# Adding the expert rows of a mixture of experts in DRAM instead of with one-hot products

## The edit

Each pair's rows, scaled by their gates, are written to one of four SBUF places, and GpSimd adds them by an accumulating indirect DMA into a zeroed table in DRAM. There are two tables, for even and odd pairs, and each has 2,048 rows, one set for each expert of the pair, and 128 more for empty slots; a scatter waits until the one before it on the same table has landed. Behind the last scatter the four partial sums of every row are loaded, 256 KB a load, and added by GpSimd and VectorE to the shared expert's output, which stays in PSUM. SyncE writes zeros to the tables near the start. The weights get 15 places instead of eight, seven of them in memory that is free behind the mixer, and the loop over the pairs is written out on every engine. The one-hot matrices and products, the split into high and low parts and the loops of before go; their removed lines, which stand in the listing above, are left out below.

```diff
-HOTS = 4
+SLOTS = 15
+SETS, YS = 2, 4
...
+    c[:, C_OFF] = T * (p // CAP)
+    c[:, C_DUMP] = 2 * T + p - T - T * (p // CAP)
...
+    sum_dram = [nc.dram_tensor(f"sum_rows{n}", [2 * T + P, D], F32, kind="Internal").ap() for n in range(SETS)]
...
+        fin = [acc_sb[:, i, 0, :] for i in range(NT)]
...
+        def weights(j):
+            w = j % SLOTS
+            return ring[:, w, :, :] if w < RING else ring_late[:, w - RING, :, :]
...
+            sp.wait_ge(zeros_ready, 1)
+            for n in range(SETS):
+                rows_v = sum_dram[n][0:2 * T, :].rearrange("(p q r) d -> p q (r d)", p=P, r=4)
+                for q in range(2 * T // P // 4):
+                    sp.dma_start(rows_v[:, q, :], zeros[:]).then_inc(zeroed, 16)
+                sp.dma_start(sum_dram[n][2 * T:2 * T + P, :], zeros[:, 0:D]).then_inc(zeroed, 16)
             sp.wait_ge(proj_done, 2 * NPROJ)
-            for s in range(RING):
-                load_slot(sp, s, s)
+            for j in range(RING):
+                load_slot(sp, j)
+            sp.wait_ge(h2i_done, 2 * CI)
+            sp.wait_ge(mix_done, NT)
+            for j in range(RING, SLOTS):
+                load_slot(sp, j)
...
+            for j in range(SLOTS, PAIRS):
+                sp.wait_ge(down_done, j - SLOTS + 1)
+                load_slot(sp, j)
+            for y in range(YS):
+                sp.wait_ge(sent[y], 16 * len(range(y, PAIRS, YS)))
+            for i in range(NT):
+                for n in range(SETS):
+                    src = sum_dram[n][0:2 * T, :].rearrange("(b t) d -> t b d", b=2)[P * i:P * (i + 1), :, :]
+                    sp.dma_start(acc_sb[:, i, 2 * n:2 * n + 2, :], src).then_inc(acc_loaded[i], 16)
...
-            for j in range(PAIRS):
+            def gather(j):
                 if j >= RING:
                     pool.wait_ge(gT_done, j - RING + 1)
...
                 pool.indirect_dma_start(out=xg[:, j % RING, :], out_offset=None, in_=xf_dram,
                                         in_offset=bass.IndirectOffsetOnAxis(ap=tok_u[:, j:j + 1], axis=0))\
                     .then_inc(gathered[j % RING], 16)
+            def send(n, j):
+                pool.wait_ge(y_out_ready, n + 1)
+                if n >= SETS:
+                    pool.wait_ge(sent[(n - SETS) % YS], 16 * ((n - SETS) // YS + 1))
+                pool.indirect_dma_start(out=sum_dram[n % SETS],
+                                        out_offset=bass.IndirectOffsetOnAxis(ap=row_u[:, j:j + 1], axis=0),
+                                        in_=y_out[:, n % YS, :], in_offset=None, compute_op=ALU.add)\
+                    .then_inc(sent[n % YS], 16)
+            for j in range(RING):
+                gather(j)
+            pool.wait_ge(rows_ready, 1)
+            pool.wait_ge(zeroed, 16 * SETS * (2 * T // P // 4 + 1))
+            for j in range(PAIRS):
+                send(j, j)
+                if j + RING < PAIRS:
+                    gather(j + RING)
+            for i in range(NT):
+                pool.wait_ge(acc_loaded[i], 16 * SETS)
+                nc.gpsimd.tensor_tensor(out=acc_sb[:, i, 0:2, :], in0=acc_sb[:, i, 0:2, :], in1=acc_sb[:, i, 2:4, :], op=ALU.add)\
+                    .then_inc(acc_pair, 1)
...
+            def y_leave(j):
                 act.wait_ge(down_done, j + 1)
                 act.wait_ge(gate_ready, j + 1)
...
+                if j >= YS:
+                    act.wait_ge(sent[j % YS], 16 * (j // YS))
+                a.activation(y_out[:, j % YS, :], bank[1][:, 0:D], ACT.Copy, scale=gate_s[:, j % RING:j % RING + 1])\
+                    .then_inc(y_out_ready, 1)
+            act.wait_ge(zeroed, 16 * SETS * (2 * T // P // 4 + 1))
+            for j in range(PAIRS + 3):
+                if j < PAIRS:
+                    act.wait_ge(gT_done, j + 1)
+                    a.activation(xgT[:, j % 2, :], bank[0][:, 0:D], ACT.Copy).then_inc(gT_ready, 1)
+                if 2 <= j < PAIRS + 2:
+                    hidden_out(j - 2)
+                if j >= 3:
+                    y_leave(j - 3)
+                if j < PAIRS:
+                    act.wait_ge(up_done, j + 1)
+                    a.activation(hr[:, j % 2, :], bank[2][:, 0:EI], ACT.Relu).then_inc(relu_ready, 1)
...
+            link(v.tensor_scalar(dump[:], tokf, float(T), cst[:, C_DUMP:C_DUMP + 1], ALU.is_equal, ALU.mult))
+            v.scalar_tensor_tensor(out=row_u[:], in0=dump[:], scalar=cst[:, C_OFF:C_OFF + 1], in1=tokf,
+                                   op0=ALU.add, op1=ALU.add).then_inc(rows_ready, 1)
+            def gate_slots(j):
+                q = j % RING
+                dve.wait_ge(gathered[q], j // RING * 16 + 16)
+                v.scalar_tensor_tensor(out=gate2[:, q, :], in0=xg[:, q, D + 2 * j:D + 2 * j + 2], scalar=1.0,
+                                       in1=cst[:, C_SIDE:C_SIDE + 2], op0=ALU.mult, op1=ALU.mult,
+                                       accum_out=gate_s[:, q:q + 1]).then_inc(gate_ready, 1)
+            for j in range(PAIRS):
+                gate_slots(j)
+                dve.wait_ge(relu_ready, j + 1)
+                v.tensor_tensor(hx[:, j % 2, :], hr[:, j % 2, :], bank[2][:, 0:EI], ALU.mult).then_inc(hid_ready, 1)
+            for i in range(NT):
+                dve.wait_ge(acc_pair, i + 1)
+                ins = v.tensor_tensor(fin[i], fin[i], acc_sb[:, i, 1, :], ALU.add)
+            link(ins)
+            def finish(g):
+                dve.wait_ge(sum_done, g + 1)
+                for i in range(GT * g, GT * (g + 1)):
+                    ins = v.tensor_tensor(fin[i], total[i], fin[i], ALU.add)
+                link(ins)
+                stats(fin, g)
+            finish(0)
             for g in range(NGR):
                 if g + 1 < NGR:
-                    dve.wait_ge(sum_done, g + 2)
-                    stats(total, g + 1)
+                    finish(g + 1)
                 shift(g)
...
-                        t.matmul(total[i], hs_sb[:, m, P * i:P * (i + 1)], sd_sb[:, m, :],
-                                 start=(m == 0 and i % 2 == 0), stop=False)
+                        ins = t.matmul(total[i], hs_sb[:, m, P * i:P * (i + 1)], sd_sb[:, m, :],
+                                       start=(m == 0 and i % 2 == 0), stop=(i % 2 == 1 and m == SC - 1))
+                    if i % 2 and chunks[-1] == SC - 1:
+                        ins.then_inc(sum_done, 1)
...
+            transpose_slots(0)
+            for j in range(PAIRS):
+                if j + 1 < PAIRS:
+                    transpose_slots(j + 1)
+                up(j)
+                if j < 4:
+                    i, m = NT - 2 + j // 2, SC // 2 * (j % 2)
+                    shared_down(i, i + 1, range(m, m + SC // 2))
+                if j >= 1:
+                    turn(j - 1)
+                if j >= 2:
+                    down(j - 2)
+            turn(PAIRS - 1)
+            down(PAIRS - 2)
+            down(PAIRS - 1)
```

More of the change, by code:

```diff
@@ L66 @@
 C_SIDE = C_PAR + 2
-NCONST = C_SIDE + 2
+C_OFF = C_SIDE + 2
+C_DUMP = C_OFF + 1
+NCONST = C_DUMP + 1
 def constants():
@@ L102, in program @@
         tri_b = sb("tri_b", [P, P], BF16)
-        with nc.sbuf_tensor("cv_sb", [P, CI, T], F32) as cv_sb:
-            pass
         with nc.sbuf_tensor("cv_low", [P, CI, T], F32R) as cv_low:
             pass
-        hot = sb("hot", [P, HOTS, T], F32R)
+        cv_sb = sb("cv_sb", [P, CI, T])
         x_sb = sb("x_sb", [P, NT, D])
@@ L115, in program @@
         xT_sb = sb("xT_sb", [P, KD, T])
+        with nc.sbuf_tensor("y_out", [P, YS, D], F32) as y_out:
+            pass
         xT_low = sb("xT_low", [P, KD, T], F32R)
@@ L121, in program @@
         sz_sb = sb("sz_sb", [P, CI, T])
+        c_sb = sb("c_sb", [P, R, T])
+        with nc.sbuf_tensor("acc_sb", [P, NT, 2 * SETS, D], F32) as acc_sb:
+            pass
         b_sb = sb("b_sb", [P, R, T])
-        c_sb = sb("c_sb", [P, R, T])
         sp_sb = sb("sp_sb", [P, R, T])
@@ L126, in program @@
         da_sb = sb("da_sb", [P, R, T])
+        with nc.sbuf_tensor("ring_late", [P, SLOTS - RING, 2, 2 * D], F32) as ring_late:
+            pass
         w_high = sb("w_high", [P, KD, NPROJ * P], F32R)
@@ L174, in program @@
         b_flat = b_sb[:, :, :].rearrange("p r t -> p (r t)")
-        token_no = c_sb[:, 1, :]
         score = sp_flat[:, 0:512].rearrange("p (i e) -> p i e", e=E)
@@ L198, in program @@
         tok_u = sb("tok_u", [P, PAIRS], U32)
+        row_u = sb("row_u", [P, PAIRS], U32)
+        dump = sb("dump", [P, PAIRS])
         with nc.sbuf_tensor("conv_part", [P, 2, HT], F32) as conv_part:
             pass
-        y_parts = sb("y_parts", [P, 2, 2, D], F32R)
+        with nc.sbuf_tensor("zeros", [P, 4 * D], F32) as zeros:
+            pass
+        spare = sb("spare", [P, 4 * D])
         gate_s = sb("gate_s", [P, RING])
@@ L225, in program @@
         sd_loaded = sem("sd_loaded")
-        ring_loaded = [sem(f"ring_loaded{s}") for s in range(RING)]
+        ring_loaded = [sem(f"ring_loaded{s}") for s in range(SLOTS)]
```

(109 more changed lines are left out.)

## What the kernel has to compute

```python
idx, w = router(x)                          # 6 of 64 experts per row, with weights
slot = position of the row in its expert    # rows from position CAP = 64 on are dropped
h  = relu(xd @ w1[e].T) ** 2                # xd: the rows of expert e, 64 x 256; h: 64 x 128
yd = h @ w2[e].T                            # 64 x 256
routed = zeros((T, D)).at[tok].add(yd[e_flat, slot] * gate)
shared = relu2(x @ su.T) @ sd.T
x = x + layernorm(shared + routed)
```

## The kernel as it stood

| what | before |
|---|---|
| timed runs, median of 3 | 285.75 us (285.16 to 287.02) |
| profiled execution, span | 284.3 us |
| TensorE busy | 246.4 us (87%) |
| weight load busy | 182.6 us (64%) |
| VectorE busy | 180.0 us (63%) |
| ScalarE busy | 116.4 us (41%) |
| GpSimd busy | 89.9 us (32%) |
| one-hot products, line 1262, 480 of them, busy | 65.1 us |
| one-hot matrices on VectorE, line 996, 32 of them, busy | 24.2 us |
| GpSimd add of 128x512, line 436, mean | 1258 ns |
| DMA traffic | 29.88 MB |

### Profiler output for the unedited kernel

The page is one execution under the profiler, slowest core; times in us unless marked ns, Lnnn a source line. Parts: engine busy times, 40 slices in busy tenths (PEclk is TensorE's granted clock), DMA queues, the critical chain, the costliest instruction groups (busy, mean ns, idle before and its releaser), DMA issues.

```text
span 284.3 us, 4478 instructions
## 1 busy us (share of the span) xinstructions
PE 246.4 (87%) x1525; PEld 182.6 (64%) x1526; DVE 180.0 (63%) x482; ACT 116.4 (41%) x267; POOL 89.9 (32%) x80
## 2 busy tenths in 40 slices
PE   8289989986979767959889999999999999999850
PEld 3268856865577645424666777787777777777650
DVE  3699998798789986895933544444334444444284
ACT  3347678664325545514203333222333333323343
POOL 1589500592343340010057533333223330000013
PEclk9759999996999995968999999999999999999995
DMA  7950000019400022001024866566665664200004
GB/s 210 367 166 0 2 1 1 0 9 387 197 0 0 3 74 74 0 0 40 0 53 127 267 198 185 181 196 190 176 172 176 188 189 148 76 0 2 1 4 144
DMA packets 14641, 29.88 MB, mean 105 GB/s; under 512 B 2976, under 2 KB 8992, under 8 KB 14624
## 3 DMA queue, kind: packets, MB, share of 16 engines
q1 hardware_dynamic: 13088, 24.42, 26.1%
q0 software_dynamic: 1536, 5.24, 6.9%
HBM read 27.30 MB, written 2.36 MB: 104 GB/s over the span
## 4 chain that ended last, share of the span: by engine, by line
PE 58%; DVE 29%; ACT 5%; issue 4%; DMA 2%; SPq 1%; POOL 0%; DVEq 0%; ACTq 0%
PE bank L1262 22%; PE bank L1234 7%; PE bank L1252 7%; DVE cv_sb L754 4%; PE bank L1125 4%; PE bank L1114 3%; DVE st L674 3%; PE bank L1244 3%; PE bank L1223 3%; DVE sp_sb L774 2%; DVE nmr L690 1%; PE bank L1073 1%; DMA w_full<-in_w_in 1%; PE bank L1061 1%; DVE cv_sb L815 1%
## 5 line engine op out<-in xcount | busy, mean ns | idle before, releaser
L1262 PEld LDWEIGHTS bank<-y_parts,hot 128*128 128x128 f32 x480 | 58.9, 188 | 11.5 <-issue 11.2
L1262 PE MATMUL bank<-y_parts,hot 128*128 128x256 f32 x480 | 65.1, 288 | 0.0
L429 POOL DMA_INDIRECT sz_sb<-xf_rows,tok_u x32 | 36.4, 1138 | 69.0 <-DVE gate L991 48.5
L996 DVE TENSOR_SCALAR hot<-c_sb 128x1024 fp32r<-128x1024 f32 x32 | 24.2, 755 | 30.8 <-PE bank L1262 30.8
L642 ACT ACTIVATE sz_sb<-bank 128x128 f32<-128x128 f32 x32 | 8.9, 278 | 71.3 <-PE bank L1234 71.3
L981 DVE SCALAR_TENSOR_TENSOR y_parts<-bank,gate_s,y_parts 128x256 fp32r<-128x256 f32 x32 | 15.5, 484 | 29.0 <-ACT y_parts L630 29.0
L1061 PE MATMUL bank<-xT_high,w_high 128*128 128x512 f32 x56 | 23.7, 422 | 1.6 <-DVE xT_low L739 1.6
L1063 PE MATMUL bank<-xT_high,w_low 128*128 128x512 f32 x56 | 23.1, 413 | 0.0
L1062 PE MATMUL bank<-xT_low,w_high 128*128 128x512 f32 x56 | 23.0, 410 | 0.0
L754 DVE SCALAR_TENSOR_TENSOR cv_sb<-xi_sb,ch_sb,cv_sb 128x512 f32<-128x512 f32 x21 | 22.1, 1051 | 0.7
L1234 PE MATMUL bank<-ring,sz_sb 128*64 128x128 f32 x256 | 21.0, 285 | 0.0
(11 more groups left out here) (161 smaller groups left out, 452.4 us busy)
## 6 DMA issues: line engine op xcount, KB each, us to landing
ring<-in_w_exp SPq DMA_DIRECT2D x32, 512.0 KB, 3.7
w_full<-in_w_in SPq DMA_DIRECT2D x7, 256.0 KB, 5.4
x_sb<-in_x SPq DMA_DIRECT2D x4, 256.0 KB, 3.9
xf_rows<-xn_sb SPq DMA_DIRECT2D x2, 512.0 KB, 2.9
out_x<-x_sb SPq DMA_DIRECT2D x4, 256.0 KB, 2.2
wh_sb<-in_w_h2i SPq DMA_DIRECT2D x1, 512.0 KB, 6.8
wo_sb<-in_w_out SPq DMA_DIRECT2D x1, 512.0 KB, 7.6
su_sb<-in_w_su SPq DMA_DIRECT2D x1, 512.0 KB, 7.3
```

The lines of the kernel that those rows point to most:

```text
L429: pool.indirect_dma_start(out=xg[:, j % RING, :], out_offset=None, in_=xf_dram, in_offset=bass.IndirectOffsetOnAxis(ap=tok_u[:, j:j + 1], ...
L996: v.tensor_scalar(hot[:, q % HOTS, :], token_no, tokf[:, bass.ds(it * RING + q, 1)], None, ALU.is_equal).then_inc(hot_ready, 1)
L1262: ins = t.matmul(total[i], hot[:, q % HOTS, P * i:P * (i + 1)], y_parts[:, q % 2, part, :], start=False, stop=False)
```

## Forecast, written ahead of the run

TensorE bound the expert loop at 3.74 us a pair; GpSimd would then set 2.7 us. From 285.75 us, 33 us saved in the loop and 23 us added behind it gave about 275 us, between 262 and 292 us.

## Measured

Slower: a run takes 2.8% more time than it did.

The changed kernel takes 293.12 us (median of 4 runs, 292.3 to 296.1), the kernel before 285.46 us in the same runs. The ratio is 1.028, with a 95% interval from 1.023 to 1.034. The profiled execution has a span of 291.2 us against 284.3 us, 6.9 us more.

A forecast was written before the change was run, and what follows sets the result against it.

The forecast's parts named there:

- the new pace: Expert loop: GpSimd issues one gather (1.18 us) and one accumulating scatter (1.3 us) a pair; with waiting, 2.7 us a pair.
- the way back: Behind the loop: sixteen loads of 256 KB take 11.4 us plus some 2.5 us to first landing; adds 3 us.
- some waiting: Expert loop, GpSimd: unsized waiting added to the 1.18 us gather and 1.3 us scatter, giving 2.7 us a pair.
- the 32 pairs save 32 x 1.05 = 33 us: Expert loop: each of 32 pairs gets 1.05 us shorter than its 3.74 us before, 33 us in all.
- should hold nothing: Expert loop: weights come 15 places ahead and were to cause no delay.
- the last landing: End of the loop: the last scatter costs about 4.5 us until it has landed.
- the sum of the prediction: Whole kernel: 285.75 us, less 33 us in the loop, plus 23 us behind it, about 275 us.
- the last one-hot products: End of the loop: these products go, taking 1 us off the 24 us added behind the loop.
- The other additions, in the norm: Final norm: adding the sums of the groups after the first costs 2.5 us more.
- one way to a slower kernel: Loop: scatters landing in 6.6 us make 3.3 us a pair, saving only 14 us, about 295 us; slower overall had chance 0.24.
- Zeroing the tables: Near the start: zeroing the sums falls into the projection's idle DMA time and costs nothing.

## Review

### Why the prediction was wrong

The prediction was 275 us, faster; measured were 293.1 us, slower. Its plan was right: the loop leaves TensorE, GpSimd's two indirect DMAs set the new pace, the loop gets shorter, and the way back takes some of it away. The step that failed is the size of the new pace: a gather of 1.18 us, a scatter of 1.3 us and "some waiting" were to make 2.7 us a pair, against 3.74 us before, and so "the 32 pairs save 32 x 1.05 = 33 us". The pace is 3.18 us.

**The main cause: the adding scatter costs GpSimd 1.58 us, and GpSimd is the pace.** The prediction put the scatter at 1.3 us, by the gather's duration, and the waiting at about 0.2 us. The trace has 1.58 us for the scatter, 0.99 us for the gather and 0.30 us ahead of each: 3.18 us. So the scatter was 0.28 us too cheap and the idle time ahead of the two 0.38 us too short, while the gather was 0.19 us too dear. The 0.30 us could have been read in the kernel before, where it stands between the first gathers; the price of the adding could not, as no DMA there adds. A gather moves 160 KB with 48 packets, an adding scatter 128 KB with 144. With the adding alone taken out of the scatter, and everything else kept, the scatter's time on GpSimd fell to 0.99 us, the period to 2.57 us and the time to 275.9 us, which is faster than before and nearly the 275 us of the forecast: with a scatter that costs about what a gather does, as the prediction supposed, the time comes near it. That it comes so near is in part luck, as the 2.57 us are less than the 2.7 us counted and make up for costs that were not. With the rows stored by SyncE instead, so that GpSimd only gathers, the kernel took 250.3 us.

**What is not the cause.** The DMA engines are 95% busy in the first half of the loop and TensorE's clock falls to 0.74, but neither holds the loop: without the weight loads inside the loop the engines are 57% busy and the period is 3.18 us as before (288.5 us in all); with idle products put before each pair's steps that bring the clock back to 0.96 to 1.00 the kernel takes 291.3 us. The weights "should hold nothing", said the prediction; they cost 2.9 us of stalls.

**The loop in numbers.** From the first gather to the last landing the sum of the prediction comes to 97 us: 126.5 us before (144.62 to 271.08, its first statistics), less 33 us for the pace and 1 us for the last one-hot products, plus 4.5 us for the last landing. The trace has 111.0 us, 14.1 us more. Eight gathers run ahead, so 24 pairs have a gather beside their scatter; these take 79.1 us (24 x 3.18 us and 2.8 us of stalls) where 24 x 2.7 = 64.8 us were counted: 14.3 us. Two other errors almost cancel. The first scatter starts 12.6 us after the first gather, as the eight first gathers and three pairs must go through before; the kernel before had 6.8 us beside its 32 periods. And the last eight scatters, with no gather between, follow each other every 2.2 us, faster than the 2.7 us counted. These eight are held by the landing, 3.8 us each: a scatter has to wait for the one two before it, on the same table.

**The way back.** From the last landing to the first statistics it was sized at 14 us for the loads of the sums and 3 us for the adds; the loads take 12.8 us and the adds 5.7 us, 18.5 us in all. The other additions, in the norm, cost 1.5 us instead of 2.5 us. With the loads and adds left out the kernel took 271.0 us, 22.1 us less. This was nearly right, and it is the reason why a small error of the pace turns the sign: the loop saves 15.4 us, the way back and these additions cost 20.0 us. A further 2.3 us, which the prediction did not have, stand at the end, behind the last store of the output, and their cause is open. In all the kernel's profiled execution is 17.0 us longer than the sum of the prediction: 14.1 us by the loop, 1.6 us by the way back, 2.3 us by the end, less 1.0 us by the additions in the norm.

**The other points.** The prediction named one way to a slower kernel: if a scatter needed 6.6 us to land, two in flight would make 3.3 us a pair and about 295 us in all. The time came out near that, but not for that reason. The landing is 4.0 us at the median, and two in flight at 4.0 us would allow a pair every 2.0 us. Only three scatters beside the weight loads needed 6.1 to 6.9 us, and these three landings make the stalls. Zeroing the tables costs nothing, as said: the first gather starts at 144.68 us, and in the kernel before at 144.62 us.

The page "DMA: Bandwidth & Descriptors" of the Trainium skill says in its section "SWDGE vs HWDGE vs iDMA" that a DMA which adds to its destination can be issued by GpSimd alone. In the traces all 32 adding scatters are in GpSimd's queue; no run here tried another engine. If that holds, this adding can't be moved to SyncE's queue, as a plain store of the rows could.

### What to carry to other kernels

When work goes from a full engine to an indirect DMA, add up the engine that issues it: duration and gap of every issue, times their number (here 1.58 + 0.99 + 2 x 0.30 us a pair), before looking at bytes and landing. The gap can be read wherever two such DMAs follow each other without a wait. Don't price an adding scatter by a gather or by a plain scatter. And a sum that was built in PSUM, where the next step reads it, has to be brought back when it is built in DRAM: here that took 18.5 us, more than the 15.4 us by which the loop got shorter.

### What the runs showed of the hardware

Adding makes an indirect scatter of 128 rows of 1 KB dearer in four places: 1.58 us of GpSimd instead of 0.99, 144 packets instead of 48, 4.0 us to landing instead of 2.5 (medians), and, with no weight loads beside it, DMA engines 61% busy at 113 GB/s instead of 33% at 106 GB/s. The page "DMA: Bandwidth & Descriptors" of the Trainium skill, section "Anatomy of one DMA — SWDGE (gpsimd) path", gives a measured fit for one DMA of GpSimd, 2.0 us plus the bytes at 436,000 bytes a us, which makes an estimate of 2.3 us for these 128 KB. The plain scatter's 2.5 us come near it; the adding one's 4.0 us do not.

The granted clock of TensorE fell to 0.74 in a loop in which it was still busy for 34.93 of 45 us, with waits for the gathered rows between the pairs. At the lower level its steps of one pair took 3.15 us, against 1.80 us (0.37 + 0.59 + 0.26 + 0.58) at a clock of 1.00 in the kernel whose rows leave by plain stores. It was 0.96 to 1.00 when five products of 128x384 were put before each pair's steps. The time hardly changed (291.3 against 293.1 us, with intervals that overlap), as GpSimd sets the pace at either level.

In the five kernels in which GpSimd issues 64 indirect DMAs the span goes on for 4.9 to 5.0 us behind the issue of the last store, in the two with 32 for 2.7 us. The scatters need not add for this: it is 5.0 us with the plain scatter too. The cause is not shown.
